# The additions of squares in phase one end one slot ahead of the norm's sums

## What was changed

The first norm's slot moves from 18 to 19. The squares of each tile get slots of their own, and in phase one the three additions each stand one slot earlier against the sums: for tiles 0 to 4 in slots 4, 2 and 1 ahead of them, for tiles 5 to 7 in slots 3, 2 and 1 ahead. The second layernorm's entries are as they were.

```diff
-STAT_AT = {0: 18, 1: 25, 2: 31, 3: 37}
-STAT_AT.update({t: 8 * t + 11 for t in range(4, T)})
+STAT_AT = {0: 19, 1: 25, 2: 31, 3: 37, 4: 43}
+STAT_AT.update({t: 8 * t + 11 for t in range(5, T)})
...
 for t in range(T):
+    at = STAT_AT[t]
     free = STAT_AT[t - 1] + 1 if t else 0
+    squares = (4, 8, 15, 16) if t == 0 else (at - 5, at - 5, at - 4, at - 3) if t < 5 else (at - 8, at - 6, at - 3, at - 3)
     for k in range(4):
         SUM_AT.setdefault(max(free, UIDX[(t, 4 + k)] + 1), []).append((t, k))
-        SQ_AT.setdefault(max(free, UIDX[(t, 2 * k + 1)] + 2) if k < 2 else STAT_AT[t] - 5 + k, []).append((t, k))
+        SQ_AT.setdefault(squares[k], []).append((t, k))
...
-    ADD1_AT[STAT_AT[t] - 3] = t
-    ADD2_AT[STAT_AT[t] - 1] = t
-    ADD3_AT[STAT_AT[t]] = t
+    ADD1_AT[at - 4 if t < 5 else at - 3] = t
+    ADD2_AT[at - 2] = t
+    ADD3_AT[at - 1] = t
```

## The computation

```python
g, v, d = x @ Wg + bg, x @ Wv + bv, x @ Wd + bd
h = linear_scan(sigmoid(g) * tanh(v), 0.001 + 0.998 * sigmoid(d))   # h[t] = a[t] * h[t-1] + xs[t]
y1 = layernorm(x + h)
xr, xk = mu_r * y1 + (1 - mu_r) * prev(y1), mu_k * y1 + (1 - mu_k) * prev(y1)
out = sigmoid(xr @ W_r) * (square(relu(xk @ W_k)) @ W_v)
y = layernorm(y1 + out)
```

## Baseline

| | |
|---|---|
| median of 3 runs | 750.74 us (749.88 to 752.46) |
| profiled execution | 749.86 us, span 748.3 us on the slowest core |
| busy PE / DVE / ACT / POOL | 703.1 / 493.5 / 440.1 / 373.4 us |
| mean granted TensorE clock, by core | 0.979 to 0.984 |
| chain of waits that ended last | PE 77%, issue 6%, DVE 6% |

### One profiled run, no edit

The page is one execution under the profiler, slowest core; times in us unless marked ns, Lnnn a source line. Parts: engine busy times, 40 slices in busy tenths (PEclk is TensorE's granted clock), DMA queues, the critical chain, the costliest instruction groups (busy, mean ns, idle before and its releaser), DMA issues.

```text
span 748.3 us, 11955 instructions; the slowest of 8 cores (746.2 to 748.3 us)
## 1 busy us (share of the span) xinstructions
PE 703.1 (94%) x3209; PEld 322.4 (43%) x3271; DVE 493.5 (66%) x485; ACT 440.1 (59%) x664; POOL 373.4 (50%) x384
## 2 busy tenths in 40 slices
PE   7799999999897989999798999999999999999994
PEld 2344444444343434444343444444444444444463
DVE  0234446777676767869685758768485867768467
ACT  1244355546363635575368759485966949595653
POOL 9154766668484857849473160705225160604332
PEclk9999999999999999999899999999999999999998
DMA  8999218585659486946115061331507051341123
GB/s 119 175 174 183 69 57 140 139 161 129 165 93 218 105 196 131 246 86 182 43 53 187 1 181 45 127 99 57 170 1 226 1 168 59 110 116 46 67 113 114
DMA packets 38993, 88.91 MB, mean 119 GB/s; under 512 B 3600, under 2 KB 5648, under 8 KB 37136
## 3 DMA queue, kind: packets, MB, share of 16 engines
q1 hardware_dynamic: 31152, 67.17, 30.6%
q0 software_dynamic: 7776, 20.97, 18.1%
HBM read 75.55 MB, written 33.55 MB: 146 GB/s over the span
## 4 chain that ended last, share of the span: by engine, by line
PE 77%; issue 6%; DVE 6%; POOL 4%; DMA 4%; ACT 2%; DVEq 0%; ACTq 0%; POOLq 0%
PE b L783 39%; PE b L759 35%; DMA wdb<-wd 4%; DVE acc L594 2%; PE b L817 1%; POOL z L327 1%; POOL aa L317 1%; DVE zqs L598 1%; PE psm L792 1%; PE psq L794 1%; DVE zq L589 1%; ACT kab L452 0%; ACT aa L412 0%; DVE z L580 0%; DVE sg L552 0%
## 5 line engine op out<-in xcount | busy, mean ns | idle before, releaser
L317 POOL TENSOR_SCALAR aa<-aa 128x512 f32<-128x512 f32 x64 | 48.1, 752 | 115.3 <-ACT aa L412 111.8
L564 DVE TENSOR_TENSOR_SCAN z<-aa,carry,sg 128x512 f32<-128x512 f32 x48 | 65.9, 1373 | 58.8 <-POOL carry L324 37.5
L327 POOL TENSOR_TENSOR z<-z,xres 128x512 f32<-128x512 f32 x48 | 96.2, 2005 | 10.3 <-POOL carry L324 9.9
L783 PE MATMUL b<-kab,wob 128*128 128x512 bf16 x439 | 97.4, 379 | 0.5
L759 PE MATMUL b<-xbf,wgb 128*128 128x512 bf16 x370 | 93.0, 394 | 1.6 <-DMA wgb<-wg 1.3
L342 POOL TENSOR_TENSOR r<-r,y1a 128x512 f32<-128x512 f32 x32 | 37.2, 1183 | 114.9 <-DVE r L629 114.8
L552 DVE TENSOR_TENSOR sg<-sg,b 128x512 f32<-128x512 f32 x64 | 43.6, 681 | 73.4 <-ACT b L409 73.4
L759 PE MATMUL b<-xbf,wdb 128*128 128x512 bf16 x370 | 88.2, 379 | 2.7 <-DMA wdb<-wd 2.4
L759 PE MATMUL b<-xbf,wvb 128*128 128x512 bf16 x364 | 88.3, 381 | 0.6
L445 ACT ACTIVATE rl<-b 128x512 f32<-128x512 f32 x64 | 37.9, 593 | 75.2 <-PE b L783 62.6
L412 ACT ACTIVATE aa<-b,bpk_s 128x512 f32<-128x512 f32 x64 | 44.1, 688 | 50.3 <-PE b L759 49.0
(11 more groups left out here) (118 smaller groups left out, 1200.4 us busy)
## 6 DMA issues: line engine op xcount, KB each, us to landing
xres<-xt SPq DMA_DIRECT2D x64, 256.0 KB, 6.3
yt<-r SPq DMA_DIRECT2D x14, 1024.0 KB, 4.5
y1d<-z SPq DMA_DIRECT2D x12, 1024.0 KB, 6.0
z<-y1d SPq DMA_DIRECT2D x32, 256.5 KB, 6.9
y1a<-y1d SPq DMA_DIRECT2D x24, 256.5 KB, 7.7
xbf<-xt POOLq DMA_DIRECT2D x10, 512.0 KB, 11.1
wgb<-wg POOLq DMA_DIRECT2D x8, 256.0 KB, 35.4
wvb<-wv POOLq DMA_DIRECT2D x8, 256.0 KB, 36.6
```

Of the source, the lines that this page charges most:

```text
L317: g.tensor_scalar(out=ring(aa, u, 2), in0=ring(aa, u, 2), scalar1=0.998, scalar2=0.001, op0=ALU.mult, op1=ALU.add).then_inc(s_aff, 1)
L327: g.tensor_tensor(out=zb, in0=zb, in1=ring(xres, u, 4), op=ALU.add).then_inc(s_z, 1)
L564: v.tensor_tensor_scan(out=zcols(t, k, k + 1), data0=ring(aa, u, 2), data1=ring(sg, u, 2), initial=carry[:, k:k + 1], op0=ALU.mult, op1=AL ...
L783: mm = p.matmul(out=bank[gidx % 6][:, :], lhsT=wt(w, k, kc), rhs=blk(rhs, kc), start=(kc == 0), stop=(kc == NB - 1))
```

## Measured

New time over old: 0.9604, so faster.

The kernel with the change takes 721.58 us (721.35 to 722.14, 4 runs), the kernel before beside it 751.6 us. The ratio is 0.9604, with a 95% interval of 0.9583 to 0.9626: faster by 4.0%. The profiled execution has a span of 719.8 us, 28.5 us less than the 748.3 us of before.

The account below looks back on a forecast made before the run. The prediction took TensorE to bound the kernel where the change acts: 750.7 us, less 22 of waits for zqs, less 10 for the fallen clock, plus 3 of remaining waits, gave about 722 us, range 715 to 734 us.

Parts of the forecast that it names:

- TensorE's wait for zqs lies on the path: Phase one: TensorE bounds the kernel, its only large wait is for the summed squares, 22.0 us in eight times.
- The term of 22 us: TensorE's eight waits for zqs, 4.7 us at most, taken off the 750.7 us in full.
- no such wait falls in phase two: Phase two: TensorE showed no wait for zqs there, so nothing was expected to be given back.
- The term of 10 us for the clock: 180 to 420 us: granted clock averages 0.96 after idle time, against 1.00 later; 0.04 of 240 us is about 10 us.
- The 3 us allowed for waits that remain: Tiles six slots apart: 3 us of waits for zqs remain, without a fallen clock.
- about 1 us was to stay: Stretch shown: add three and zqs end near 267.9 us, wanted near 266.9 us, so about 1 us of wait could stay.
- every addition moves one slot earlier: VectorE's additions: each comes one slot, some 5 us, earlier, with add three and zqs ahead of the previous slot's scan.
- behind the scan of their own slot: Timeline before: third addition (2.22 us) and the one making zqs (0.84 us) start behind their own slot's scan, at 266.93 us.
- The strongest way to end slower: Squeezed VectorE and ScalarE hold up bank evacuation; TensorE waits some 5 us more per eight tiles, about 755 us; slower 0.03.

## Afterwards

### Why the prediction was right

The main cause, shown: at the first layernorm of tiles 1 to 7 TensorE, which bounds this kernel, stood idle in front of psq (the sum of squares) until VectorE had zqs (the squares added up), and its granted clock fell behind five of these seven waits on the slowest core. The change makes the third of VectorE's additions, and with it zqs, early enough. The wait went from 22.0 to 2.5 us and the clock between 180 and 420 us from 0.96 to 1.00. With the third addition alone moved forward the kernel took 726.0 us, with all of the change but that addition 750.7 us, against 751.5 us before and 721.6 us with the whole change.

The forecast was 722 us, from 750.7 - 22 - 10 + 3, with 715 to 734 us as its range; 721.58 us was measured. That it came within half a microsecond is partly luck: the kernel before took 751.6 us beside the change, so 30.0 us went where 29 had been forecast. Point by point:

- That TensorE's wait for zqs lies on the path and its whole length comes back: right. Moving only psq's matmul behind sixteen matmuls of the next slot, with every addition as late as before, gave 721.1 us.
- The term of 22 us: 19.5 us went. 0.78 us of the 22.0 was never within the change's reach: it is the wait of a second layernorm, at 707 us before, and just as long after. The forecast said that no such wait falls in phase two; two do. The other is tile 7's, 3.14 us in the fourth slot of phase two, and it went with those of phase one, so the sum lost only the 0.78 us.
- The term of 10 us for the clock: right in kind, and at most 3 us too large. With useless matmuls put into the five longer waits, so that psq came as late as ever, the kernel took 743.5 us, 8.0 us less (7.0 to 9.8 us by the ratio's interval). That is a net figure: on the profiled slowest core of that kernel a sixth wait, not filled, was 0.3 us longer than before and the clock fell behind it, which cost another 1.7 us. With these two added back, an estimate, the five falls cost up to about 10 us. 19.5 us and 8 to 10 us cover the 28.5 us by which the profiled spans differ.
- The 3 us allowed for waits that remain: 1.7 us stayed at tiles 1 to 3 (0.34, 0.35 and 1.02 us), and the clock did not fall behind them, as forecast. At tile 4, where about 1 us was to stay, none did: the third addition took 1.22 us there, in place of the 2.22 us that the forecast took from the trace of before. Why it was shorter was not tested.
- That every addition moves one slot earlier: not quite. For tiles 5 to 7 the first addition stays three slots ahead of the sums, and for tile 0 the additions stay where they were and the sums come a slot later. The sum does not hang on either: the second and the third addition do move for tiles 1 to 7, and tile 0 had no wait.
- That the additions stood "behind the scan of their own slot": named wrongly. The additions of a slot come ahead of that slot's product and scan; what stood in front of the third was the scan of the slot ahead of the sums. The sum used the right one ("ahead of the scan of the slot before the sums"), so the number did not suffer.
- The strongest way to end slower, VectorE and ScalarE holding up the banks: it showed, at 0.2 us for one product and 0.2 us for one scaling, and no more. VectorE was busy 190.19 of 240 us where it had been 176.52, and that still left room.

What the forecast left open is the share of the other moves. The squares and the first two additions gain nothing by themselves: with them early and the third late, 750.7 us, and at tile 4, the one read, the scan in front of the third addition waited longer for GpSimd's carry (0.91 us in place of 0.24 us) and started at the same time against the sums. With the third already early they are worth the difference between 726.0 and 721.6 us. The waits for zqs shorten from 5.4 to 2.5 us, and one fall of the clock, behind a wait of 1.92 us on the slowest core, is gone. That this comes of the second addition alone, whose 1.22 us leave the slot in which the third now stands, is argued from the timeline; no run moved it without the squares and the first.

### What to carry to other kernels

When the engine that bounds a kernel waits for a short chain on another engine, read from the timeline which instruction of that chain starts late, and what stands directly in front of it in its engine's order; one instruction moved in front of a scan gave 25.4 of 30 us here, while moving its inputs alone gave nothing. Look at both ends: putting other matmuls of the bounding engine in front of the one that waits gave the same 30 us without a change to the chain. And price TensorE's idle time with what the clock does behind it: 19.5 us of wait came with 8 to 10 us more.

### What the runs showed of the hardware

TensorE's clock can fall behind a wait of 2 us, but the length of the wait does not settle it. In the kernel before, all eight cores have nearly the same waits for zqs. Behind tile 1's, 1.38 us, the granted clock fell on no core; behind tile 2's, 2.88 us, on five of eight; behind tile 3's, 3.9 us, on all eight. Behind tile 5's, 1.65 to 2.0 us, it fell on three, and a wait of 1.96 us on one core lowered it while one of 1.96 us on another did not. The kernel with the third addition alone moved shows it in one execution: of two cores with a wait of 1.92 us that ends just after 226 us, core 0 keeps 1.00 and core 6 does not. Windows of PE (busy, count, granted clock, DMA share, GB/s), first core 0 and core 6 of that kernel, then the place behind the longest wait of the kernel before:

```profile
226.00:231.00 5.00, 4.93 (x23) 1.00 1.03 305
226.00:231.00 5.00, 4.74 (x14) 0.66 1.01 295
363.00:368.00 5.00, 4.24 (x11) 0.50 0.19 52
```

In the second, PE is nearly as busy as in the first and does 14 matmuls in place of 23. What decides between the two cores was not tested. For a kernel on eight cores, whose time is the slowest core's, one core's fall is enough: that core took 724.8 us, the other seven 720.3 to 723.2 us.

The Trainium skill, "TensorE: Matmul & The Clock Gate", Part 1, has two states, 1.2 and 2.4 GHz, between which the engine's activity decides. The trace agrees in the two levels: the third window's 0.50 is the lower one, and where TensorE hardly waits, over 420 to 690 us of the kernel after, the granted clock is 1.00.
